# Routed experts on tokens sorted by expert, in blocks of 128 slots

### What is the reference?

```python
xn = _layernorm(x)
x = x + attention(xn) + moe(xn)
# attention: 16 heads, keys of 16, values of 64; queries, keys and values l2-normalized
sim = einsum('bhid,bhjd->bhij', queries, keys)
attn = square(relu(sim))
aggr = einsum('bhij,bhjd->bhid', attn, values)
out = tanh_norm(aggr) * tanh(silu(gates))            # then @ Wout
# moe: 16 experts of width 128, two groups of four are kept, then the top 4 experts of a token
g, u = einsum('th,eih->tei', x, gate_w), einsum('th,eih->tei', x, up_w)
yo = einsum('tei,ehi->teh', silu(g) * u, down_w)
combine = zeros((T, E)).at[arange(T)[:, None], tidx].add(tw)
routed = einsum('te,teh->th', combine, yo)
return routed + shared                               # shared: one MLP of width 256
```

### What does the change do?

The routing now gives every pair of a token and a chosen expert a slot; the slots of an expert begin on a multiple of 128. Matmuls against a triangle of ones count the ranks, and a short chain on VectorE makes the slot numbers, the shares and the expert of each of 32 blocks. The normalized tokens, in high and low halves, are written by 16 indirect transfers a sequence to their slots in memory, which was filled with token rows before. Eight transposing loads of 512 slots bring them back with the features on the partitions. A unit is then 512 slots, four blocks; the expert of a block is read into a register of TensorE, and its weights are addressed by it. There are 2 shared and 8 such units a sequence in place of 18, each with its own accumulation in PSUM, which ScalarE evicts. The rows go to memory, 16 indirect transfers a sequence gather them by token, and VectorE multiplies by the share and adds, in place of the multiplication in each unit. `UNIT_AT` gives the rounds of the units: 0, 1 and 8 to 15 in the first sequence, 0, 1 and 6 to 13 in the second. The splitting of weight chunks moves to the rounds of `CHUNKS_AT`. The expert weights, gate weights and output weights are loaded on ScalarE's queue, four experts at a time.

```diff
+UNIT_AT = ((0, 1) + tuple(range(8, 16)), (0, 1) + tuple(range(6, 14)))
+EARLY_AT = 3
+INDEX_AT, COMBINE_AT = (2, 14), (3, 15)
+ROWS_AT = 7
+SCATTER_AT = {(0, 3): range(0, 4), (0, 4): range(4, 8), (0, 5): range(8, 12), (0, 6): range(12, 16),
+              (0, 15): range(0, 8), (1, 2): range(8, 12), (1, 3): range(12, 16)}
+GATHER_AT = {(1, 0): (0, 1), (1, 1): (2, 3)}
...
+            def load_slots(b, g):
+
+
+                if g == 0:
+                    sp.wait_ge(scattered, 16 * NB * TOP * (b + 1))
+                    if b:
+                        sp.wait_ge(combined, NB * TOP * b)
+                if g >= 2:
+                    sp.wait_ge(u_full, upto(b, UNITS, ES + g - 1))
+                if b == 0 and g == 1:
+                    sp.wait_ge(rows_lo, B)
+                sp.dma_start_transpose(xs[g % 2], slot_rows[g * T:(g + 1) * T, :]).then_inc(xs_loaded[g % 2], 16)
+
+            def keep_slots(b, g):
+
+
+                sp.wait_ge(ys_done, 2 * (GROUPS * b + g + 1))
+                sp.dma_start(result_rows[b][g * T:(g + 1) * T, :].rearrange("(k p) d -> p k d", p=P),
+                             ysl[:, g % 2, :, :]).then_inc(ys_kept[g % 2], 16)
...
-            def weigh(b, e):
-
-
-                r = e - ES
-                dve.wait_ge(silu_done, upto(b, EA, e + 1))
-                dve.wait_ge(comb_loaded[r % NC_], upto(b, 16 * (E + 2 * NP_) // NC_, 16 * (r // NC_ + 1)))
-                tt(sg[:, e % 2, :], sg[:, e % 2, :], comb[:, r % NC_, :], ALU.mult).then_inc(sgc_done, 1)
...
+            def combine(b):
+
+
+                dve.wait_ge(index_step, INDEX_STEPS * (b + 1))
+                dve.wait_ge(early_done, upto(b, KD, KD))
+                if b == 0:
+                    dve.wait_ge(y_done, KD)
+                for q in range(TOP):
+                    dve.wait_ge(gathered[q], 16 * NB * (b + 1))
+                    for k in range(NB):
+                        n = NB * TOP * b + NB * q + k
+                        if q:
+                            dve.wait_ge(combined, n - NB + 1)
+                        at = k * TOP + q
+                        v.scalar_tensor_tensor(out=y_sb[:, b, k, :], in0=gathered_row(NB * q + k),
+                                               scalar=share_of[:, b, at:at + 1], in1=y_sb[:, b, k, :],
+                                               op0=ALU.mult, op1=ALU.add).then_inc(combined, 1)
+                    yield
+
+            def hidden(b, n):
+
+                dve.wait_ge(silu_done, upto(b, UNITS, n + 1))
+                dve.wait_ge(u_full, upto(b, UNITS, n + 1))
+                dve.wait_ge(h_lo, upto(b, UNITS, n))
+                dve.wait_ge(h_hi, upto(b, UNITS, n))
+                up = up_bank(b, n)
+                v.scalar_tensor_tensor(out=hf[:, :], in0=up[:, :], scalar=up_scale[:, part_of(n):part_of(n) + 1],
+                                       in1=sg[:, :], op0=ALU.mult, op1=ALU.mult).then_inc(hf_done, 1)
...
+            def evict_slots(b, g):
+
+
+                act.wait_ge(down_done, upto(b, UNITS, ES + g + 1))
+                turn = (GROUPS * b + g) // 2
+                if turn:
+                    act.wait_ge(ys_kept[g % 2], 16 * turn)
+                if b == 0 and g == 0:
+                    act.wait_ge(wa_lo, SPLIT_BEFORE + KD)
+                if b and g < 2:
+                    act.wait_ge(combined, NB * TOP * b)
+                for m in range(2):
+                    a(ysl[:, g % 2, 2 * m:2 * m + 2, :].rearrange("p k d -> p (k d)"), acc[m][:, :], ACT.Copy,
+                      scale=out_scale[:, 1:2]).then_inc(ys_done, 1)
...
+            def scatter(b, n):
+
+                k, q = n % NB, n // NB
+                if n == 0:
+                    pool.wait_ge(rows_lo, b + 1)
+                    pool.wait_ge(index_step, INDEX_STEPS * (b + 1))
+                    if b == 0:
+                        pool.wait_ge(slots_filled, 16 * GROUPS)
+                    else:
+                        for m in range(2):
+                            pool.wait_ge(xs_loaded[m], 16 * (GROUPS // 2) * b)
+                at = k * TOP + q
+                nc.gpsimd.indirect_dma_start(
+                    slot_rows, bass.IndirectOffsetOnAxis(ap=slot_of[:, b, at:at + 1], axis=0),
+                    row_parts[b][:, k, :], None).then_inc(scattered, 16)
+
+            def gather(b, qs):
+
+                for n in range(2):
+                    pool.wait_ge(ys_kept[n], 16 * (GROUPS // 2) * (b + 1))
+                pool.wait_ge(u_full, upto(b, UNITS, UNITS))
+                for q in qs:
+                    for k in range(NB):
+                        at = k * TOP + q
+                        nc.gpsimd.indirect_dma_start(
+                            gathered_row(NB * q + k), None, result_rows[b],
+                            bass.IndirectOffsetOnAxis(ap=slot_of[:, b, at:at + 1], axis=0)).then_inc(gathered[q], 16)
...
+            held = {}
+
+            def expert_at(b, g, j):
+
+                if (b, g, j) not in held:
+                    n = NB * g + j
+                    held[b, g, j] = pe.value_load(chosen_by[0:1, b, n:n + 1], min_val=ES, max_val=EA - 1) * (2 * EW)
+                return held[b, g, j]
+
+            def chosen_part(at, low, begin, width):
+
+                return split[:, bass.ds(at + low * EW + begin, width)]
+
             def gate_up(b, kind, n, bank):
 
-                part, full = (gate_part, g_full) if kind == "g" else (up_part, u_full)
-                if b == 0:
-                    pe.wait_ge(lo_done, n + 1)
-                weights_first(b, bank[:, :], [part(n, 0, m) for m in range(KD)],
-                              [part(n, 1, m) for m in range(KD)]).then_inc(full, 1)
+                part, begin, full = (gate_part, 0, g_full) if kind == "g" else (up_part, KD * P, u_full)
+                if n < ES:
+                    if b == 0:
+                        pe.wait_ge(lo_done, n + 1)
+                    weights_first(b, bank[:, :], [part(n, 0, m) for m in range(KD)],
+                                  [part(n, 1, m) for m in range(KD)]).then_inc(full, 1)
+                    return
+                g = n - ES
+                if kind == "g":
+                    if b == 0 and g == 0:
+                        pe.wait_ge(lo_done, EA)
+                    pe.wait_ge(xs_loaded[g % 2], 16 * ((GROUPS * b + g) // 2 + 1))
+                    pe.wait_ge(index_step, INDEX_STEPS * (b + 1))
+                slots_of = xs[g % 2]
+                for j in range(NB):
+                    at, cols = expert_at(b, g, j), slice(j * P, (j + 1) * P)
+                    ins = products(bank[:, cols], ([chosen_part(at, 0, begin + m * P, P) for m in range(KD)],
+                                                   [chosen_part(at, 1, begin + m * P, P) for m in range(KD)]),
+                                   ([slots_of[:, m, cols] for m in range(KD)],
+                                    [slots_of[:, KD + m, cols] for m in range(KD)]))
+                ins.then_inc(full, 1)
...
             def down(b, n):
 
-                pe.wait_ge(h_hi, upto(b, EA, n + 1))
-                pe.wait_ge(h_lo, upto(b, EA, n + 1))
+                pe.wait_ge(h_hi, upto(b, UNITS, n + 1))
+                pe.wait_ge(h_lo, upto(b, UNITS, n + 1))
                 if n == 0:
                     pe.wait_ge(y_done, upto(b, KD, 0))
-                if n == EARLY:
+                if n == ES:
                     pe.wait_ge(early_done, upto(b, KD, KD))
+                if n > ES:
+                    pe.wait_ge(ys_done, 2 * (GROUPS * b + n - ES))
                 for k in range(NB):
-                    ins = by_tokens(k, hh[:, n % 2, :], hl[:, n % 2, :], down_part(n, 0), down_part(n, 1),
-                                    first=(n in (0, EARLY)), last=(n == EARLY - 1))
-                    if n == E - 1 and k == 0:
-                        ins.then_inc(qk_free, 32)
+                    if n < ES:
+                        w_high, w_low = down_part(n, 0), down_part(n, 1)
+                    else:
+                        at = expert_at(b, n - ES, k)
+                        w_high, w_low = chosen_part(at, 0, GU_W, D), chosen_part(at, 1, GU_W, D)
+                    ins = by_tokens(k, hh[:, n % 2, :], hl[:, n % 2, :], w_high, w_low,
+                                    first=(n == 0 or n >= ES), last=(n >= ES - 1))
                 ins.then_inc(down_done, 1)
```

More of the change, by code:

```diff
@@ L26 @@
 I32 = mybir.dt.int32
+U32 = mybir.dt.uint32
 ALU = mybir.AluOpType
@@ L117 @@
 UNIT1_AT = (7, 8)
-ROUTE_AT = range(8, 14)
+ROUTE_AT = range(8, 12)
 HEADS_AT = range(10, 15)
@@ L337, in squares, with up_bank, unit_at @@
             return (ring[:, (s - NQ) % NR_, :] if s < NQ + 2 * NB - 2 else (sq_u, sq_a)[s % 2]), NR_
[L339 to L343, removed]
+        def up_bank(b, n):
+            return av if b == 0 and n == 0 else wk
+        def unit_at(b, i):
+            return UNIT_AT[b].index(i) if i in UNIT_AT[b] else None
         def half_cols(n):
@@ L459, in body @@
```

(97 more changed lines are left out.)

468 lines of the change are left out of this document (272 added, 196 removed).

### What does the profiler show before the change?

The page is one execution under the profiler, slowest core; times in us unless marked ns, Lnnn a source line. Parts: engine busy times, 40 slices in busy tenths (PEclk is TensorE's granted clock), DMA queues, the critical chain, the costliest instruction groups (busy, mean ns, idle before and its releaser), DMA issues.

```text
span 401.1 us, 5970 instructions; the slowest of 8 cores (394.6 to 401.1 us)
## 1 busy us (share of the span) xinstructions
PE 351.3 (88%) x2000; PEld 182.9 (46%) x2000; DVE 300.7 (75%) x575; ACT 223.9 (56%) x343; POOL 120.7 (30%) x93
## 2 busy tenths in 40 slices
PE   1999576877699899999999949999999999999994
PEld 1465132223255435443545736454454445445473
DVE  3689899999998998899667963556655875645863
ACT  3675735434479575757757612564644545464941
POOL 0058069455314311111111532211216412121173
PEclk9999889889999989999999978999999999999999
DMA  7968996301011053110026965010214102002031
GB/s 198 307 238 139 120 322 216 101 26 26 26 30 53 1 132 78 29 26 29 3 76 115 129 159 104 2 27 28 53 26 97 37 26 53 28 8 85 18 106 52
DMA packets 19965, 33.38 MB, mean 83 GB/s; under 512 B 2720, under 2 KB 12064, under 8 KB 19040
## 3 DMA queue, kind: packets, MB, share of 16 engines
q1 hardware_dynamic: 19936, 33.01, 34.0%
HBM read 29.72 MB, written 3.28 MB: 82 GB/s over the span
## 4 chain that ended last, share of the span: by engine, by line
issue 59%; POOL 18%; DVE 8%; DMA 5%; PE 5%; SPq 2%; ACT 1%; POOLq 0%; DVEq 0%
POOL hl L1397 8%; POOL v_sb L1390 3%; DMA kt<-qk_rows 3%; POOL qk_st L1409 3%; PE wk L1437 2%; DMA id<-ident 2%; SPq L420 2%; POOL sq_u L1409 1%; DVE x_sb L561 1%; POOL sq_a L1409 1%; DVE ring L694 1%; DVE hf L713 1%; PE acc L1624 1%; DVE slots L820 1%; DVE vn_a L604 1%
## 5 line engine op out<-in xcount | busy, mean ns | idle before, releaser
L694 DVE TENSOR_TENSOR ring<-ring 128x1024 f32<-128x1024 f32 x64 | 81.5, 1275 | 47.5 <-ACT ring L1211 47.2
L1397 POOL TENSOR_TENSOR hl<-hf,hh 128x512 f16<-128x512 f32 x36 | 43.7, 1213 | 218.1 <-ACT hh L1227 218.1
L1543 PE MATMUL av<-ring,v_sb 128*64 128x512 f32 x256 | 65.6, 630 | 10.8 <-DVE ring L694 10.7
L1211 ACT ACTIVATE ring<-sim_pair 128x1024 f32<-128x1024 f32 x64 | 65.1, 1018 | 15.6 <-PE sim_pair L1524 11.5
L1437 PE MATMUL wk<-xh,slots 128*128 128x512 f16 x260 | 68.9, 388 | 4.7 <-DVE slots L820 3.8
L1227 ACT ACTIVATE hh<-hf 128x512 f16<-128x512 f32 x36 | 22.6, 628 | 67.3 <-DVE hf L713 67.3
L1567 PE MATMUL acc<-slots,hh 128*128 128x256 f16 x144 | 39.2, 272 | 3.1 <-POOL hl L1397 2.3
L1437 PEld LDWEIGHTS wk<-xh,slots 128*128 128x128 f16 x260 | 23.0, 99 | 38.4 <-issue 16.9
L1437 PE MATMUL wk<-xl,slots 128*128 128x512 f16 x130 | 39.3, 384 | 0.0
L1569 PE MATMUL acc<-slots,hl 128*128 128x256 f16 x144 | 39.2, 272 | 0.0
L1568 PE MATMUL acc<-slots,hh 128*128 128x256 f16 x144 | 39.2, 272 | 0.0
(11 more groups left out here) (275 smaller groups left out, 653.5 us busy)
## 6 DMA issues: line engine op xcount, KB each, us to landing
comb<-comb_rows SPq DMA_DIRECT2D x32, 256.0 KB, 3.9
slots<-w_exp SPq DMA_DIRECT2D x6, 1152.0 KB, 15.8
comb<-head_rows SPq DMA_DIRECT2D x32, 128.0 KB, 3.0
raw_wa<-wa SPq DMA_DIRECT2D x2, 1024.0 KB, 15.6
qt<-qk_rows SPq DMA_DIRECT2D x16, 128.0 KB, 5.3
kt<-qk_rows SPq DMA_DIRECT2D x16, 128.0 KB, 9.0
qk_rows<-qk_st SPq DMA_DIRECT2D x6, 256.0 KB, 2.9
x_sb<-x SPq DMA_DIRECT2D x2, 512.0 KB, 10.9
```

The source lines that it names most:

```text
L694: tt(tiles, tiles, tiles, ALU.mult).then_inc(square_done, 2)
L1211: a(ring[:, 2 * s % NR_:2 * s % NR_ + 2, :], sim_pair[s % 2][:, :, :], ACT.Relu).then_inc(relu_done, 2)
L1397: tt(hl[:, n % 2, :], hf[:, n % 2, :], hh[:, n % 2, :], ALU.subtract).then_inc(h_lo, 1)
L1543: ins = mm(av[64 * half:64 * half + 64, :], v_sb[:, j, h * DV:(h + 1) * DV], ring[:, (2 * s + half) % NR_, :], start=(j == 0), stop=(j == ...
```

### How fast was the old version?

| | us |
|---|---|
| device time, median of 3 runs | 405.09 (404.67 to 406.23) |
| the profiled execution, its own time | 402.84 |
| its span, slowest core (394.6 to 401.1 over the cores) | 401.1 |
| TensorE matmul busy | 351.3 (88%) |
| VectorE busy | 300.7 (75%) |
| ScalarE busy | 223.9 (56%) |
| GpSimd busy | 120.7 (30%) |

### Did it help?

The kernel now needs 23.3% more time.

The changed kernel takes 500.87 us (497.94 to 505.11), against 405.66 us for the kernel before beside it: ratio 1.2333, interval 1.2248 to 1.2418. It is 95 us slower. In some executions the cores of one die run at a lower granted clock and take longer: the medians and the ranges in brackets are of all executions, the ratios and intervals of those without it, of which the experiment with register loads alone has one. The slowest core of the profiled execution spans 498.2 us, where the one before spanned 401.1.

The account below looks back on a forecast made before the run. The prediction took VectorE as the limit in the first sequence, TensorE in the second. From 405 us: 5 off for the second, 15 more for the first, 3 for gathers, about 418, called 415 for some overlap; range 380 to 450.

Parts of the forecast that it names:

- The price of a sorted unit: TensorE, one sorted unit: 6.5 us if narrower matmuls are no cheaper, 9.5 us with register addresses; 4.1 us before.
- the 0.109 that I had taken as a floor: Gate and up on TensorE: 48 matmuls of 128 columns at 0.109 us each, 5.2 us a unit.
- My 3 us for addresses: TensorE, sorted unit: some 60 register weight addresses at an assumed 0.05 us each, taking it from 6.5 to 9.5 us.
- The second sequence, forecast 5 us shorter: TensorE: sixteen routed units, 66 us, become eight sorted ones, 52 to 76 us; 5 us saved was taken.
- The first sequence, forecast 15 us longer: Sorted units packed in rounds 8 to 15, early idle TensorE time unused: about 15 us more, after 5 of other savings.
- the two halves: First sequence: early rounds about 80 us, filled by weight splitting; rounds 8 to 15 about 100 us; against some 160.
- The end: End of the kernel: sixteen gathers issued on GpSimd ahead of the last low halves cost an estimated 3 us.
- The way to the other side: Both sequences become shorter, a sorted unit takes 3.9 us, the kernel about 372 us; faster was given 0.34.
- first half: TensorE, sorted units: matmuls of 128 columns cost half of 0.109 us.
- Its second half: TensorE, sorted units: register addresses hide behind the matmuls of 128 columns.

Follow-up runs that it names:

- the experiment with register loads alone: The changed kernel with fixed weight addresses but each block's register load kept on TensorE's queue: 469.41 us (463.91 to 473.06).

### Why was the prediction wrong?

**The measured cause.** The changed kernel took 500.87 us, 95 us more than before. Two costs make 79 of them and they add: choosing the weights by a register on TensorE's queue, and moving rows by indirect transfers from GpSimd. With the expert of each block fixed when the kernel is built it took 453.8 us (47 less), with plain transfers in place of the indirect ones 467.6 us (33 less), with both 421.6 us (79 less). The remaining 16 us are in the main a later start: the first relu on ScalarE began at 68.9 us in the last of these kernels and at 53.1 before. Stretches below are read between the starts of such relus, two of which fall in each round.

**Direction and size.** I forecast slower with 0.60 and 415 us, at most 450. The direction held; the size, 10 us of loss, was far off 95, and the range did not hold it.

**The price of a sorted unit** (gate, up and down over four blocks of 128 sorted slots) on TensorE. I took 6.5 us for its narrow matmuls alone and up to 9.5 with addresses from registers. The units read took 6.9 and 7.5 us, inside the band, but of other parts, which is luck. Narrow matmuls cost nothing: the kernel before with its gate and up in blocks of 128 columns ran at 1.0009 of its time (0.9975 to 1.0043), and with fixed experts 24 of them took 1.36 us, 0.057 each, half the 0.109 that I had taken as a floor from matmuls of 256 columns. With fixed experts a unit took 4.0 us, so the registers cost 3 us or a little more; sixteen units at 3 us are 48 us, and fixing the experts gave 47. My 3 us for addresses came from an assumed 0.05 us for each of 60, and no run shows that term: the trace has 40 address instructions a unit and four register loads. With the loads kept and only the addresses fixed, the stretches with sorted units gave back 36 of 48 us, so a unit pays some 2.2 us for computing addresses and 0.75 for loading registers.

The Trainium skill, in "TensorE: Matmul & The Clock Gate", section "Back-to-back issue gap", gives about 81 ns for a matmul of 128 columns in a stream with weight loads and about 56 ns for one by itself. By the first figure gate and up of a unit would be an estimated 3.9 us. With fixed experts 24 such matmuls, each with its own weight load, took 1.36 us, 57 ns each, so here the measurement decides against the first.

**The second sequence, forecast 5 us shorter, was 35.6 us longer** in its rounds: this is the step that failed. I added up TensorE's time over the sequence: 16 units at 4.1 us against 8 at 6.5 to 9.5. That sum was about right for the busy time, which went from 108.5 to 106.4 us, and it says nothing of the rounds. A round with a sorted unit went from 7.0 to 9.9 us, at once and in full, since TensorE was busy 55.4 of 56.3 us there before. A round without one can give back only what TensorE alone held up, and there the other engines took over: the head of the sequence (five rounds) went from 37.0 to 54.7 us while TensorE was busy 28.6 of those. Plain transfers from SyncE's queue brought this stretch back to 37.3 us, so the indirect ones from GpSimd are its loss: TensorE waited 5.6 us for the low half of a shared unit that stood behind eight gathers on GpSimd (0.5 us with plain transfers), and ScalarE stood idle for 10.0 us, which went with the indirect transfers and whose cause is open. On the cores 4 to 6 of the other die, which have the first wait and not the second, the stretch took 45.6 to 46.5 us; that it comes back no further than 37, with one unit in place of five, is in part the 6.3 us of combining on VectorE, which kept TensorE waiting 4.8 us. My sum had no term for the scatters, gathers and additions at this place.

The Trainium skill, in "SBUF — State Buffer", section "SBUF: two separate sides", says that GpSimd and VectorE share a pair of ports as an exclusive lock, and that a VectorE instruction with two SBUF inputs takes it too against a GpSimd one that reads SBUF. The trace agrees as far as it goes: on the six cores where the 16 additions of VectorE fell among the scatters of the second sequence, one scatter took 3.3 to 6.4 us to issue where most took 0.96, and on the two where the additions came after them none took over 1.8. No run took the additions away.

**The first sequence, forecast 15 us longer, was 34.8 us longer** from its first relu to its last round. The form was right: the early rounds could not use TensorE's idle time, and the later ones were filled by their units. I set the two halves at 80 and 100 us and they took 96.1 and, for seven rounds, 88.7; the stretch of before, which I put at some 160, took 150.0. So the later rounds came out as forecast, 12.7 us each against 12.5, and the miss is in the early ones, where I expected less than the 86.9 us of before. Fixed experts with plain transfers bring the later rounds to 64.5 us (63.1 before), so nearly all of their loss is again the registers. The eight early rounds took 88.4 us even then, with two units where there were eight: 16 of the 18 chunks of expert weights are split in them, VectorE is busy for 73.8 of the 88.4 us, and TensorE for 58.9. That this work sets their length was not tried, and the rows bear it out only in part: before, VectorE was busy for 84.1 of 86.9 us there, and with 10 us less of its work the stretch is no shorter.

**The start had no term at all** and gave 16.4 us. Eight megabytes of weights on ScalarE's queue (four loads of 1536 KB, two of 1024) are now issued ahead of the return of the queries and keys through memory, where four loads of 1152 KB stood, and the four stores of the latter took 16 to 20 us to land where they had taken 2 to 6:

```profile
qk_rows<-qk_st SPq DMA_DIRECT2D x2, 256.0 KB, 17.1
qk_rows<-hh SPq DMA_DIRECT2D x1, 256.0 KB, 20.4
qk_rows<-hl SPq DMA_DIRECT2D x1, 256.0 KB, 19.9
```

These are the transfers issued from 25 to 50 us in the changed kernel, KB and median us to landing. With the late weights loaded behind them the first relu came at 49.7 us, but the third stayed at 80 and the kernel took 511.3 us, as the maxima over the weights, which GpSimd and VectorE take ahead of the first unit, then waited instead. So the order of the loads is not all of it: nearly all weights are needed early, in either order. That this need makes the start late is argued, as no kernel was run in which they are needed later.

**The end**, forecast 3 us longer for 16 gathers, was 13.2 us longer; plain transfers took 4.5 of them off. ScalarE stood idle for 8.7 and 3.8 us there beside the gathers, released as in the second sequence by nothing that the profile shows, and with plain transfers no such idle time is left, though other waits take part of its place. The remaining 8.7 us were not traced to one thing.

**The way to the other side** that I named, narrow matmuls at half price and registers hidden, at 372 us, had its first half true. Its second half cost 47 us. With both granted, as in the kernel with fixed experts, the time was 453.8 us, and with plain transfers besides 421.6, as the TensorE time that was freed lies for the most part in rounds that did not get shorter by it.

### What carries over to other kernels?

Halving the work of the busiest engine pays only in the rounds that this engine holds: go through the rounds one by one, and ask which engine sets each once the work is gone, and in which rounds the remaining work is packed. Choosing weights by a register puts loads and address computations on TensorE's own queue, here 4 and 40 for the 60 matmuls of a unit; with matmuls of 0.057 us that took a unit from 4.0 to some 7 us, so count these instructions beside the matmuls. When data is moved through memory by many small transfers, count their issue time on the issuing engine and look for what else of that engine the next stage waits for: here it was one low half of 1.2 us behind eight gathers.

### What did the runs show of the hardware?

- A matmul of 128 columns in float16 with its own weights took 0.057 us at the full granted clock, four for the price of one of 512 columns (the unit took 4.1 us either way).
- With addresses computed from a register the same matmuls took 0.08 us each, and a group of six behind a register load came after a gap of 0.43 us; with the load alone the gap was 0.15 to 0.25 us. On TensorE's queue a register load took 0.30 us and an address instruction 0.046 us; 36 us over 640 of the latter are an estimated 0.056 us each.
- That cost can hide. In the unit from 189.85 us of the changed kernel TensorE had its down section at the lower clock (0.50 granted from 194.0 to 196.5 us) and six matmuls of 512 columns to do ahead of the up; of the 28 address instructions that its queue ran from 193.2 us on, for the down and the up, 24 had started before the up's first matmul at 198.08, and the up took 1.34 us, 0.057 a matmul again.
- An indirect transfer of 128 rows took GpSimd about 0.96 us, a scatter of 1 KB rows and a gather of 1 KB rows alike, with 0.27 us to the next one.
- After 5.6 us of waiting TensorE also ran slower: the down matmuls of a shared unit at 313.2 us start 0.21 us apart, where at the full granted clock they start 0.11 apart: the 1.2 GHz level. The mean granted clock of these five rounds at the head of the second sequence was 0.75 (1.00 before).
- ScalarE stood idle for 10.0 us from 325.3 us on, amid the indirect transfers, and for 8.7 and 3.8 us near the end, beside the gathers, released by nothing that the profile shows. The cores 0 to 3 have such idle time at the first place (1.6 to 10.0 us), the cores 4 to 7 none, and with plain transfers no core has it. Its cause stays open.
